# Expert products in another order of passes, and a last stage with two load queues and four buffers

## The chip, the cores and the metric

The kernel runs on one core of one Trainium2 chip. The metric is the device time of one execution in microseconds (us). Times given for the kernel are medians of several executions; the profile is one further execution.

## The reference, cut to what matters

A language-model tower of two layers runs over 16 x 512 tokens with 192 features. The change touches its last part, a mixture of experts with a residual:

```python
x = layernorm(hidden_states, ln_gamma, ln_beta)
tokens = x.reshape(-1, D)                       # 8192 x 192
probs = softmax(tokens @ router_w)              # 8 experts
topw, topi = top_k(probs, 2)                    # two experts a token
...
h = silu(einsum('td,edf->etf', tokens, w1))     # w1: 8 x 192 x 768
y = einsum('etf,efd->etd', h, w2)               # w2: 8 x 768 x 192
out = einsum('te,etd->td', gates, y)
return residual + out
```

Everything is float32. The kernel computes an expert only for the tokens that chose it: 2 x 8192 token-expert pairs, sorted by expert into groups of 256 rows, and each expert's last group filled up with empty rows, at most 72 groups in all.

## The kernel before, in words

The tower's earlier stages (tokens, neighbourhood attention, dense layer, set attention, routing) come first and are not touched. Two functions are.

**The expert products, `slot_products` (L2606 to L2830).** A loop over the 72 groups. Each engine runs its own program and the engines meet at semaphores; the order of the work is written out by hand.

- POOL gathers the 256 rows of a group from memory with indirect DMAs (L2684), and scatters the group's result rows back (L2700).
- ACT copies the last 64 features of each row a second time (L2785), so that after the transpose they lie on partitions 0 to 63 and on 64 to 127.
- TensorE turns the rows (`turn_x`, L2723, four transposes into `turned_ps`), and VectorE scales them out of PSUM into `xT` (`scale`, L2809).
- TensorE's `first` makes the 768 hidden values in six blocks of 128, called m. The 192 features are contracted in two pieces: 128 rows in a full pass (L2737) and 64 rows in a half-height pass (L2740). Even m take the half pass on rows 0 to 63 and odd m on rows 64 to 127. Each float32 product is two passes in the trace. Before, `first` goes by pairs p = 0, 1, 2: two full products, then their two 64-row products, and `hid_ps` holds two pairs in four banks.
- ACT applies silu to one pair at a time (`function`, L2780), into `hid`.
- TensorE's `second` (L2750) multiplies `hid` with w2 into `out_ps`, and VectorE copies that to `y` (`copy`, L2817).
- SP loads w2 (L2652) and w1 (L2646, and L2649 for the 64 rows) of a later group's expert into the buffer of the same parity.

TensorE's order in the loop is `first(g+1)`, `turn_x(g+2)`, `second(g)`. `turned_ps` and `out_ps` have two banks each, one for each parity of the group.

**The last stage, `combine_experts` (L2833 to L2878).** 16 groups of 512 tokens. SP loads the two result rows of each token (L2846, two DMAs of 384 KB a group, n = 0 and n = 1) into one of two buffers, when VectorE has used that buffer's contents. VectorE multiplies by the gates and adds to `H` (L2870, eight instructions a group), and ACT stores the finished group (L2877).

Of the kernel before, what the change touches and what calls it, by code (L numbers as in the profile page):

```python
# [25 lines left out]
P = 128  # L26
# [2579 lines left out]
def slot_products(nc, idn, gamma, beta, w1, w2, hidden, tokens, results, group_expert, x_rows, y_rows):  # L2606
# [5 lines left out]
    with ExitStack() as part:  # L2612
# [11 lines left out]
        hid_ps = pt.ps("hid_ps", [P, 4, 2, GROUP_ROWS])  # L2624
        turned_ps = pt.ps("turned_ps", [P, 2, 2, GROUP_ROWS])
        out_ps = pt.ps("out_ps", [P, 2, SEQ])
# [10 lines left out]
        with nc.Block() as block:  # L2637
# [77 lines left out]
            def _(pe):  # L2715
                def turn_x(g, j, turn):
                    pe.wait_ge(gathered[j], turn * (16 * SK) + 16 * SK)
                    pe.wait_ge(doubled, g + 1)
                    if not (isinstance(g, int) and g < 2):
                        pe.wait_ge(turned_copied, g - 1)  # L2720
                    for n in range(2):
                        for k in range(SK):
                            last = pe.transpose(turned_ps[:, j % 2, n, P * k:P * k + P], x[:, j, k, P * n:P * n + P], idn[:, :])  # L2723
                    last.then_inc(turned_done, 1)

                def first(g, j, pair):

                    c = j % 2
                    pe.wait_ge(w1_in[c], pair * 48 + 48)
                    pe.wait_ge(turned_copied, g + 1)  # L2730
                    for p in range(HALVES):
                        at = (j * HALVES + p) % 2
                        if not (isinstance(g, int) and g * HALVES + p < 2):
                            pe.wait_ge(func_done, g * HALVES + (p - 1))
                        for odd in range(2):
                            m = 2 * p + odd
                            pe.matmul(hid_ps[:, 2 * at + odd, 0, :], w1_sb[:, c, P * m:P * m + P], xT[:, c, 0, :], start=True, stop=False)  # L2737
                        for odd in range(2):
                            half = slice(REST * odd, REST * odd + REST)
                            pe.matmul(hid_ps[:, 2 * at + odd, 0, :], w1_rest[half, c, p, :], xT[half, c, 1, :],  # L2740
                                      start=False, stop=True).then_inc(hid_done, 1)

                def second(g, c, pair):
                    pe.wait_ge(w2_in[c], pair * 16 + 16)
                    pe.wait_ge(func_done, g * HALVES + HALVES)
                    if not (isinstance(g, int) and g < 2):
                        pe.wait_ge(out_copied, g - 1)
                    for k in range(SK):
                        for m in range(M):
                            last = pe.matmul(out_ps[:, c, D * k:D * k + D], hid[:, c, m, P * k:P * k + P],  # L2750
                                             w2_sb[:, c, m, :], start=(m == 0), stop=(m == M - 1))
# [20 lines left out]
            def _(act):  # L2772
                def function(g, j):
# [3 lines left out]
                    for p in range(HALVES):  # L2777
                        act.wait_ge(hid_done, g * M + (2 * p + 2))
                        at = 2 * ((j * HALVES + p) % 2)
                        act.activation(hid[:, c, 2 * p:2 * p + 2, :], hid_ps[:, at:at + 2, 0, :], ACT.Silu).then_inc(func_done, 1)  # L2780
# [21 lines left out]
            def _(dve):  # L2802
                def scale(g, c):
# [4 lines left out]
                    for n in range(2):  # L2808
                        last = dve.tensor_scalar(xT[:, c, n, :], turned_ps[:, c, n, :], affine[:, n, 0:1], affine[:, n, 1:2],  # L2809
# [3 lines left out]
                def copy(g, c, pair):  # L2813
# [3 lines left out]
                    dve.tensor_copy(y[:, c, :, :].rearrange("p k d -> p (k d)"), out_ps[:, c, 0:SK * D]).then_inc(out_copied, 1)  # L2817
# [15 lines left out]
def combine_experts(nc, H, gates, y_rows, rows_out, stored):  # L2833

    with ExitStack() as part:
        pt = Store(nc, part, "combine")
        y = pt.sb("y", [P, 2, 2, TT, D])
        loaded = [pt.sem("loaded_even"), pt.sem("loaded_odd")]
        added = pt.sem("added")
        with nc.Block() as block:  # L2840

            @block.sync
            def _(sp):
                def load(g, half):
                    for n in range(2):
                        sp.dma_start(y[:, half, n, :, :], y_rows[bass.ds(g * SEQ + n * TOKENS, SEQ), :].rearrange("(k p) d -> p k d", p=P)  # L2846
                                     ).then_inc(loaded[half], 16)

                load(0, 0)
                load(1, 1)  # L2850
                with sp.Fori(1, GROUPS // 2) as it:
                    for half in range(2):
                        g = it * 2 + half

                        sp.wait_ge(added, g * (2 * TT) - 2 * TT)
                        load(g, half)

            @block.vector
            def _(dve):
                with dve.Fori(0, GROUPS // 2) as it:  # L2860
                    for half in range(2):
                        g = it * 2 + half
                        dve.wait_ge(loaded[half], it * 32 + 32)
                        for n in range(2):
                            if n:
                                dve.wait_ge(added, g * (2 * TT) + TT)  # L2866
                            for k in range(TT):
                                t = bass.ds(g * TT + k, 1)
                                dst = H[:, t, :].rearrange("p t d -> p (t d)")
                                dve.scalar_tensor_tensor(dst, y[:, half, n, k, :], gates[:, n, t], dst, ALU.mult, ALU.add).then_inc(added, 1)  # L2870
# [309 lines left out]
```

## Time and profile before

| | |
|---|---|
| median of 3 executions | 4828.72 us (4823.44 to 4838.06) |
| the profiled execution's own time | 4832.13 us |
| its span (first to last instruction) | 4830.3 us |
| TensorE, VectorE, ACT, POOL busy | 85%, 59%, 45%, 23% of the span |
| mean granted TensorE clock | 0.91 of 2.4 GHz |
| expert products, from 4050 us to 4754 us | TensorE busy 678.29 of 704 us |
| last stage, from 4754 us to the end | VectorE busy 44.92 us, TensorE idle |

The busy shares are averages over many stages with different limits; what an edit is worth is read in the stage that it lies in. "PE" is TensorE's matrix work and "PEld" the loading of its weights, which overlaps PE. "SPq" and "ACTq" are DMAs that SP and ACT issue.

### The profile page before, as it was taken

To read this page: it belongs to the slowest core of one execution; us is meant where nothing else is said; L and a number is where in the kernel's file an instruction comes from. 1 tells how busy PE (TensorE), PEld (TensorE's weight loads), DVE (VectorE), ACT (ScalarE), POOL (GpSimd) and SP (SyncE) were. 2 spreads that over 40 slices of the span, in tenths; PEclk is the share of its full clock that TensorE was granted. 3 is DMA by queue.
4 is the path that set the end of the run, shared out by engine and by line. 5 is a ranking of instruction groups with operands and counts; after the bars stand their busy time and mean duration, and the time that the engine had idled before them with its cause. 6 is when DMAs were issued, how large, how long until landed. Compare 5 with 4: busy or idle time off the path is not lost. (4 is left out here: it accounts for less than half of the span.)

```text
span 4830.3 us, 75042 instructions
## 1 busy us (share of the span) xinstructions
PE 4085.4 (85%) x21194; PEld 2131.2 (44%) x21194; DVE 2837.1 (59%) x5008; ACT 2157.3 (45%) x4552; POOL 1106.3 (23%) x1378
## 2 busy tenths in 40 slices
PE   4769999997599999884888869979999878999992
PEld 3323333333223333342266646634444465777772
DVE  3978888836888888546144433257778766111114
ACT  2536666634456666532166622145556530222220
POOL 5730000004700000002022210012222141444440
PEclk8879999998789999995599989989999958999996
DMA  7642222203622222000001110054444212555566
GB/s 87 175 130 79 76 76 77 71 0 91 183 74 78 76 77 79 27 0 7 2 3 49 26 36 0 3 101 81 87 81 84 54 59 68 166 166 168 169 169 190
DMA packets 464509, 389.62 MB, mean 81 GB/s; under 512 B 67453, under 2 KB 420912, under 8 KB 464368
## 3 DMA queue, kind: packets, MB, share of 16 engines
q1 hardware_dynamic: 439024, 346.98, 27.3%
q0 software_dynamic: 16896, 34.63, 3.5%
q10 hardware_dynamic: 8448, 6.29, 0.4%
q8 instruction: 69, 1.13, 0.1%
q14 instruction: 72, 0.59, 0.0%
HBM read 282.70 MB, written 103.83 MB: 80 GB/s over the span
## 5 line engine op out<-in xcount | busy, mean ns | idle before, releaser
L798 DVE TENSOR_REDUCE att_neg_max<-att_s_ps 128x1 f32<-128x512 f32 x1536 | 995.7, 686 | 197.4 <-PE att_s_ps L612 190.5
L740 ACT ACTIVATE att_probs<-att_st_ps 128x1024 f32<-128x1024 f32 x768 | 749.9, 1016 | 406.8 <-PE att_st_ps L675 406.8
L612 PE MATMUL att_s_ps<-main_H 96*128 96x512 bf16 x1536 | 556.2, 395 | 100.4 <-DVE att_neg_max L798 61.8
L675 PE MATMUL att_st_ps<-main_H 99*128 99x512 bf16 x1536 | 460.4, 382 | 14.0 <-issue 6.6
L656 PE MATMUL att_o_ps<-att_probs,att_v_sb 128*32 128x512 f32 x3072 | 410.9, 607 | 1.4 <-ACT att_probs L740 1.4
L612 PEld LDWEIGHTS att_s_ps<-main_H 96*128 96x128 bf16 x1536 | 132.9, 97 | 613.9 <-DVE att_neg_max L798 507.7
L773 POOL CAST att_max_parts<-att_neg_max 128x16 bf16<-128x16 f32 x96 | 19.0, 198 | 1216.0 <-DVE att_neg_max L798 1216.0
L2750 PE MATMUL slots_out_ps<-slots_w,slots_hid 128*128 128x192 f32 x1728 | 292.7, 326 | 0.0
L2809 DVE TENSOR_SCALAR slots_xT<-slots_turned_ps,slots_affine 128x256 f32<-128x256 f32 x144 | 71.7, 540 | 373.6 <-PE slots_turned_ps L2723 373.6
L2750 PEld LDWEIGHTS slots_out_ps<-slots_w,slots_hid 128*128 128x128 f32 x1728 | 279.1, 190 | 0.3 <-issue 0.3
L915 PE MATMUL dense_out_ps<-dense_staged,tok_wf 128*128 128x512 f32 x576 | 251.4, 599 | 16.0 <-ACT dense_staged L902 16.0
L2780 ACT ACTIVATE slots_hid<-slots_hid_ps 128x512 f32<-128x512 f32 x216 | 129.1, 598 | 279.4 <-PE slots_hid_ps L2740 279.4
L2381 ACT ACTIVATE sets_probs<-sets_logits,sets_less_high 128x17 f32<-128x17 f32 (+3 forms) x768 | 239.8, 320 | 8.0 <-DVE sets_less_high L2481 7.9
L2454 DVE TENSOR_TENSOR sets_outer<-sets_rep_ps,sets_v_rep 128x2048 f32<-128x2048 f32 x96 | 218.7, 2278 | 38.3 <-PE sets_rep_ps L2201 28.6
L2737 PE MATMUL slots_hid_ps<-slots_xT,slots_w 128*128 128x256 f32 x864 | 237.7, 398 | 0.0
L476 PE MATMUL proj_v_ps<-tok_wv,proj_staged 128*128 128x384 f32 x256 | 128.9, 665 | 100.8 <-DVE proj_v_sb L509 100.8
L2700 POOL DMA_INDIRECT y_rows<-slots_y,slots_index_out x144 | 142.3, 988 | 293.1 <-DVE slots_y L2817 269.6
L675 PEld LDWEIGHTS att_st_ps<-main_H 99*128 99x128 bf16 x1536 | 137.4, 98 | 121.4 <-ACT att_probs L740 33.5
L2142 POOL TENSOR_TENSOR sets_probs<-sets_probs,sets_recip 128x204 f32<-128x204 f32 (+1 forms) x64 | 106.2, 1659 | 358.3 <-DVE sets_recip L2487 358.3
L915 PEld LDWEIGHTS dense_out_ps<-dense_staged,tok_wf 128*128 128x128 f32 x576 | 110.7, 193 | 155.5 <-issue 155.5
L2737 PEld LDWEIGHTS slots_hid_ps<-slots_xT,slots_w 128*128 128x128 f32 x864 | 150.7, 190 | 59.5 <-issue 47.8
L2190 PE MATMUL sets_ring<-sets_xT,sets_wqkv 96*128 96x512 f32 x320 | 161.4, 630 | 4.1 <-DVE sets_tail L2491 3.4
(319 smaller groups left out, 7258.5 us busy)
## 6 DMA issues: line engine op xcount, KB each, us to landing
slots_w<-in_L_ffn_w_dram SPq DMA_DIRECT2D x72, 576.0 KB, 4.2
main_H<-q_parts SPq DMA_DIRECT2D x576, 64.0 KB, 2.2
main_H<-k_parts SPq DMA_DIRECT2D x576, 64.0 KB, 2.2
sets_v_rep<-v_rows SPq DMA_DIRECT2D x256, 128.0 KB, 4.6
slots_w<-in_L_ffn_w_dram SPq DMA_DIRECT2D x72, 384.0 KB, 4.3
v_rows<-proj_v_sb SPq DMA_DIRECT2D x96, 256.0 KB, 3.2
att_v_sb<-v_rows SPq DMA_DIRECT2D x96, 256.0 KB, 2.9
q_parts<-main_H SPq DMA_DIRECT2D x96, 192.0 KB, 2.3
```

Of the source, the lines that this page charges most:

```text
L612: pe.matmul(s_ps[:, m % 2, :], q_sb[0:96, s, h, P * q:P * q + P], k_sb[0:96, s, h, :], start=True, stop=True).then_inc(s_done, 1)
L656: last = pe.matmul(o_ps[PAD * h:PAD * h + PAD, :], v_sb[:, s, t, PAD * h:PAD * h + PAD], probs[:, t % 2, h, :], start=(t == 0), stop=(t == ...
L675: last = pe.matmul(st_ps[:, h, :], k_sb[0:ROWS, s, h, P * t:P * t + P], q_sb[0:ROWS, s, h, :], start=True, stop=True)
L740: act.activation(probs[:, t % 2, 2 * half:2 * half + 2, :], st_ps[:, 2 * half:2 * half + 2, :], ACT.Exp, scale=SCALE).then_inc(exp_done, 1)
L798: dve.tensor_reduce(neg_max[:, s % 2, h, q:q + 1], s_ps[:, m % 2, :], AX.X, ALU.max, negate=True).then_inc(s_read, 1)
L915: last = pe.matmul(out_ps[:, half, m, :], wf[:, g, P * m:P * m + P], staged[:, half, g, :], start=(g == 0), stop=(g == NG - 1))
L2190: last = pe.matmul(to, wqkv[:, c, n, :], xT[:, c, :], start=(c == 0), stop=(c == 1))
L2381: last = act.activation(probs[:, q, h, 0:w], logits[:, q % 2, h, 0:w], ACT.Exp, bias=less_high[:, q % 2, h:h + 1], accum_out=density[:, q, ...
L2454: dve.tensor_tensor(outer[:, r % 2, :, :], rep_ps[:, :, :], v_rep[:, r // 2, :, :], ALU.mult).then_inc(outer_done, 1)
L2700: pool.indirect_dma_start(y_rows[:, :], bass.IndirectOffsetOnAxis(ap=index_out[:, c, k:k + 1].bitcast(U32), axis=0), y[:, c, k, :], None). ...
L2737: pe.matmul(hid_ps[:, 2 * at + odd, 0, :], w1_sb[:, c, P * m:P * m + P], xT[:, c, 0, :], start=True, stop=False)
L2750: last = pe.matmul(out_ps[:, c, D * k:D * k + D], hid[:, c, m, P * k:P * k + P], w2_sb[:, c, m, :], start=(m == 0), stop=(m == M - 1))
```

## The change

In `slot_products`, `first` now makes six full products one after another and then six 64-row products in a row, as three pairs on the two halves of the array. For this `hid_ps` grows to six banks, and `turned_ps` and `out_ps` shrink to one bank each, so the waits on `turned_copied`, `func_done` and `out_copied` now ask for the group just before. In `combine_experts` there are four buffers in place of two, n = 0 is loaded by SP and n = 1 by POOL, VectorE waits for each half by itself, and all loops are unrolled.

```diff
@@ -2621,9 +2621,9 @@
         xT = pt.sb("xT", [P, 2, 2, GROUP_ROWS])
         hid = pt.sb("hid", [P, 2, M, GROUP_ROWS])
         y = pt.sb("y", [P, 2, SK, D])
-        hid_ps = pt.ps("hid_ps", [P, 4, 2, GROUP_ROWS])
-        turned_ps = pt.ps("turned_ps", [P, 2, 2, GROUP_ROWS])
-        out_ps = pt.ps("out_ps", [P, 2, SEQ])
+        hid_ps = pt.ps("hid_ps", [P, M, 2, GROUP_ROWS])
+        turned_ps = pt.ps("turned_ps", [P, 2, GROUP_ROWS])
+        out_ps = pt.ps("out_ps", [P, SEQ])
         w1_in = [pt.sem("w1_in_even"), pt.sem("w1_in_odd")]
         w2_in = [pt.sem("w2_in_even"), pt.sem("w2_in_odd")]
         gathered = [pt.sem(f"gathered{n}") for n in range(4)]
@@ -2716,11 +2716,11 @@
                 def turn_x(g, j, turn):
                     pe.wait_ge(gathered[j], turn * (16 * SK) + 16 * SK)
                     pe.wait_ge(doubled, g + 1)
-                    if not (isinstance(g, int) and g < 2):
-                        pe.wait_ge(turned_copied, g - 1)
+                    if not (isinstance(g, int) and g == 0):
+                        pe.wait_ge(turned_copied, g)
                     for n in range(2):
                         for k in range(SK):
-                            last = pe.transpose(turned_ps[:, j % 2, n, P * k:P * k + P], x[:, j, k, P * n:P * n + P], idn[:, :])
+                            last = pe.transpose(turned_ps[:, n, P * k:P * k + P], x[:, j, k, P * n:P * n + P], idn[:, :])
                     last.then_inc(turned_done, 1)
 
                 def first(g, j, pair):
@@ -2728,26 +2728,22 @@
                     c = j % 2
                     pe.wait_ge(w1_in[c], pair * 48 + 48)
                     pe.wait_ge(turned_copied, g + 1)
-                    for p in range(HALVES):
-                        at = (j * HALVES + p) % 2
-                        if not (isinstance(g, int) and g * HALVES + p < 2):
-                            pe.wait_ge(func_done, g * HALVES + (p - 1))
-                        for odd in range(2):
-                            m = 2 * p + odd
-                            pe.matmul(hid_ps[:, 2 * at + odd, 0, :], w1_sb[:, c, P * m:P * m + P], xT[:, c, 0, :], start=True, stop=False)
-                        for odd in range(2):
-                            half = slice(REST * odd, REST * odd + REST)
-                            pe.matmul(hid_ps[:, 2 * at + odd, 0, :], w1_rest[half, c, p, :], xT[half, c, 1, :],
-                                      start=False, stop=True).then_inc(hid_done, 1)
+                    for m in range(M):
+                        if m % 2 == 0 and not (isinstance(g, int) and g == 0):
+                            pe.wait_ge(func_done, g * HALVES + (m // 2 - HALVES + 1))
+                        pe.matmul(hid_ps[:, m, 0, :], w1_sb[:, c, P * m:P * m + P], xT[:, c, 0, :], start=True, stop=False)
+                    for m in range(M):
+                        half = slice(REST * (m % 2), REST * (m % 2) + REST)
+                        pe.matmul(hid_ps[:, m, 0, :], w1_rest[half, c, m // 2, :], xT[half, c, 1, :], start=False, stop=True).then_inc(hid_done, 1)
 
                 def second(g, c, pair):
                     pe.wait_ge(w2_in[c], pair * 16 + 16)
                     pe.wait_ge(func_done, g * HALVES + HALVES)
-                    if not (isinstance(g, int) and g < 2):
-                        pe.wait_ge(out_copied, g - 1)
+                    if not (isinstance(g, int) and g == 0):
+                        pe.wait_ge(out_copied, g)
                     for k in range(SK):
                         for m in range(M):
-                            last = pe.matmul(out_ps[:, c, D * k:D * k + D], hid[:, c, m, P * k:P * k + P],
+                            last = pe.matmul(out_ps[:, D * k:D * k + D], hid[:, c, m, P * k:P * k + P],
                                              w2_sb[:, c, m, :], start=(m == 0), stop=(m == M - 1))
                     last.then_inc(out_done, 1)
 
@@ -2776,8 +2772,7 @@
                         act.wait_ge(out_done, g - 1)
                     for p in range(HALVES):
                         act.wait_ge(hid_done, g * M + (2 * p + 2))
-                        at = 2 * ((j * HALVES + p) % 2)
-                        act.activation(hid[:, c, 2 * p:2 * p + 2, :], hid_ps[:, at:at + 2, 0, :], ACT.Silu).then_inc(func_done, 1)
+                        act.activation(hid[:, c, 2 * p:2 * p + 2, :], hid_ps[:, 2 * p:2 * p + 2, 0, :], ACT.Silu).then_inc(func_done, 1)
 
                 def double(g, j, turn):
 
@@ -2806,7 +2801,7 @@
                         dve.wait_ge(hid_done, g * M - M)
                     dve.sem_inc(scaling, 1)
                     for n in range(2):
-                        last = dve.tensor_scalar(xT[:, c, n, :], turned_ps[:, c, n, :], affine[:, n, 0:1], affine[:, n, 1:2],
+                        last = dve.tensor_scalar(xT[:, c, n, :], turned_ps[:, n, :], affine[:, n, 0:1], affine[:, n, 1:2],
                                                  ALU.mult, ALU.add)
                     last.then_inc(turned_copied, 1)
 
@@ -2814,7 +2809,7 @@
                     dve.wait_ge(out_done, g + 1)
                     if not isinstance(pair, int) or pair:
                         dve.wait_ge(stored[c], pair * (16 * SK))
-                    dve.tensor_copy(y[:, c, :, :].rearrange("p k d -> p (k d)"), out_ps[:, c, 0:SK * D]).then_inc(out_copied, 1)
+                    dve.tensor_copy(y[:, c, :, :].rearrange("p k d -> p (k d)"), out_ps[:, 0:SK * D]).then_inc(out_copied, 1)
 
                 dve.wait_ge(affine_in, 16 * 6)
                 scale(0, 0)
@@ -2832,42 +2827,43 @@
 
 def combine_experts(nc, H, gates, y_rows, rows_out, stored):
 
+
+    AHEAD = 4
     with ExitStack() as part:
         pt = Store(nc, part, "combine")
-        y = pt.sb("y", [P, 2, 2, TT, D])
-        loaded = [pt.sem("loaded_even"), pt.sem("loaded_odd")]
+        y = pt.sb("y", [P, AHEAD, 2, TT, D])
+        loaded = [[pt.sem(f"loaded{c}_{n}") for n in range(2)] for c in range(AHEAD)]
         added = pt.sem("added")
         with nc.Block() as block:
 
+            def load(eng, g, n):
+                c = g % AHEAD
+                if g >= AHEAD:
+                    eng.wait_ge(added, (g - AHEAD) * (2 * TT) + (n + 1) * TT)
+                eng.dma_start(y[:, c, n, :, :], y_rows[g * SEQ + n * TOKENS:g * SEQ + n * TOKENS + SEQ, :].rearrange("(k p) d -> p k d", p=P)
+                              ).then_inc(loaded[c][n], 16)
+
             @block.sync
             def _(sp):
-                def load(g, half):
-                    for n in range(2):
-                        sp.dma_start(y[:, half, n, :, :], y_rows[bass.ds(g * SEQ + n * TOKENS, SEQ), :].rearrange("(k p) d -> p k d", p=P)
-                                     ).then_inc(loaded[half], 16)
-
-                load(0, 0)
-                load(1, 1)
-                with sp.Fori(1, GROUPS // 2) as it:
-                    for half in range(2):
-                        g = it * 2 + half
-
-                        sp.wait_ge(added, g * (2 * TT) - 2 * TT)
-                        load(g, half)
+                for g in range(GROUPS):
+                    load(sp, g, 0)
+
+            @block.gpsimd
+            def _(pool):
+                for g in range(GROUPS):
+                    load(pool, g, 1)
 
             @block.vector
             def _(dve):
-                with dve.Fori(0, GROUPS // 2) as it:
-                    for half in range(2):
-                        g = it * 2 + half
-                        dve.wait_ge(loaded[half], it * 32 + 32)
-                        for n in range(2):
-                            if n:
-                                dve.wait_ge(added, g * (2 * TT) + TT)
-                            for k in range(TT):
-                                t = bass.ds(g * TT + k, 1)
-                                dst = H[:, t, :].rearrange("p t d -> p (t d)")
-                                dve.scalar_tensor_tensor(dst, y[:, half, n, k, :], gates[:, n, t], dst, ALU.mult, ALU.add).then_inc(added, 1)
+                for g in range(GROUPS):
+                    c = g % AHEAD
+                    for n in range(2):
+                        dve.wait_ge(loaded[c][n], 16 * (g // AHEAD + 1))
+                        if n:
+                            dve.wait_ge(added, g * (2 * TT) + TT)
+                        for k in range(TT):
+                            t = g * TT + k
+                            dve.scalar_tensor_tensor(H[:, t, :], y[:, c, n, k, :], gates[:, n, t:t + 1], H[:, t, :], ALU.mult, ALU.add).then_inc(added, 1)
 
             @block.scalar
             def _(act):
```

## Rows read from the trace of the kernel before

**Rows 1.** Stretches: us, then each engine busy (x instructions), clock, DMA share, GB/s.

```profile
4050.00:4754.00 704.00, 678.29 (x3750) 522.24 (x3748) 116.00 (x230) 152.52 (x289) 312.68 (x432) 0.98 0.56 161
4754.00:4831.00 77.00, 0.00 (x0) 0.00 (x0) 44.92 (x128) 0.00 (x0) 0.00 (x0) 0.50 0.78 245
```

**Rows 2.** Timeline of TensorE over one group: start us, us, instructions.

```profile
4307.10 1.03 PE L2737 MATMUL slots_hid_ps<-slots_xT,slots_w 128*128 128x256 f32 x4
4308.06 0.70 PE L2740 MATMUL slots_hid_ps<-slots_xT,slots_w_rest 64*128 64x256 f32 x4
4308.69 1.13 PE L2737 MATMUL slots_hid_ps<-slots_xT,slots_w 128*128 128x256 f32 x4
4309.75 0.70 PE L2740 MATMUL slots_hid_ps<-slots_xT,slots_w_rest 64*128 64x256 f32 x4
...
4312.08 0.66 PE L2723 MATMUL slots_turned_ps<-main_idn,slots_x 128*128 128x128 f32 x4
...
4316.47 0.38 PE L2737 MATMUL slots_hid_ps<-slots_xT,slots_w 128*128 128x256 f32 x1
```

**Rows 3.** Waits, 4050 to 4750 us: total us, times, longest.

```profile
PEld slots_hid_ps L2740 <- issue: 72.0, 216, 0.7
...
PEld slots_hid_ps L2737 <- issue: 47.8, 144, 0.4
```

**Rows 4.** Timeline of TensorE in an earlier stage: 64-row passes in a row.

```profile
3500.80 0.58 PE L2224 MATMUL sets_ring<-sets_k_diag,sets_qkv 64*128 64x184 f32 x2
3501.22 0.28 PE L2225 MATMUL sets_ring<-sets_heads_a,sets_q_tail 64*128 64x4 f32 x2
```

**Rows 5.** Timeline of VectorE, then ACT, in the groups of rows 2.

```profile
4303.63 1.00 DVE L2809 TENSOR_SCALAR slots_xT<-slots_turned_ps,slots_affine 128x256 f32<-128x256 f32 x2 [5.14 <-PE slots_turned_ps L2723]
4307.40 0.56 DVE L2817 COPY slots_y<-slots_out_ps 128x384 f32<-128x384 f32 x1 [2.77 <-PE slots_out_ps L2750]
...
4312.22 0.60 ACT L2780 ACTIVATE slots_hid<-slots_hid_ps 128x512 f32<-128x512 f32 x1 [1.09 <-PE slots_hid_ps L2740]
```

**Rows 6.** Timeline of SP, and the landing of its 64-row weights.

```profile
4316.67 0.39 SPq L2652 DMA_DIRECT2D slots_w<-in_L_ffn_w_dram  x1
...
4318.81 1.31 SPq L2649 DMA_DIRECT2D slots_w_rest<-in_L_ffn_w_dram  x2
...
DMA to landing us min/median/max: 3.6/4.2/4.8
```

**Rows 7.** Timeline of TensorE at the end of the expert products.

```profile
4733.78 8.07 PE L2750 MATMUL slots_out_ps<-slots_w,slots_hid 128*128 128x192 f32 x48
```

**Rows 8.** Timeline of POOL, same groups.

```profile
4303.96 0.97 POOL L2684 DMA_INDIRECT slots_x<-x_rows,slots_index  x1 [0.30 <-issue]
...
4308.79 0.99 POOL L2700 DMA_INDIRECT y_rows<-slots_y,slots_index_out  x1 [3.67 <-DVE slots_y L2817]
4310.09 0.98 POOL L2700 DMA_INDIRECT y_rows<-slots_y,slots_index_out  x1 [0.30 <-issue]
```

**Rows 9.** Chain that ended last, in the last stage: start us, us, what.

```profile
4754.42 0.39 SPq L2846
...
4783.30 0.37 SPq L2846
...
4792.61 0.37 SPq L2846
...
4826.94 0.33 DVE main_H L2870
```

**Rows 10.** Timeline of VectorE at the start of the last stage.

```profile
4759.39 1.41 DVE L2870 SCALAR_TENSOR_TENSOR main_H<-combine_y,experts_gates,main_H 128x192 f32 x4 [16.95 <-DMA combine_y<-y_rows]
4760.95 2.72 DVE L2870 SCALAR_TENSOR_TENSOR main_H<-combine_y,experts_gates,main_H 128x192 f32 x8 [0.15 <-DVE main_H L2870]
4763.82 1.41 DVE L2870 SCALAR_TENSOR_TENSOR main_H<-combine_y,experts_gates,main_H 128x192 f32 x4 [0.15 <-DVE main_H L2870]
```

**Rows 11.** DMA packets and issues, 4752 to 4831 us.

```profile
DMA packets 25344, 18.88 MB, mean 239 GB/s; under 512 B 768, under 2 KB 25344, under 8 KB 25344
...
combine_y<-y_rows SPq DMA_DIRECT2D x32, 384.0 KB, 4.5
```

**Rows 12.** Stretches of 2 us, columns as in rows 1.

```profile
4756.00:4758.00 2.00, 0.00 (x0) 0.00 (x0) 0.00 (x0) 0.00 (x0) 0.00 (x0) 0.50 1.01 334
...
4782.00:4784.00 2.00, 0.00 (x0) 0.00 (x0) 1.13 (x4) 0.00 (x0) 0.00 (x0) 0.50 1.09 368
```

## The prediction, made before the changed kernel ran

> **What bounds the kernel now.** First the engines by stretch [rows 1]. In the expert products, from 4050 to 4754 us, TensorE is busy 678 of 704 us at a granted clock of 0.98; no other engine reaches half of that, and the DMA share is 0.56. There the time is TensorE's, and only what shortens TensorE's own sequence counts. After 4754 TensorE does nothing: VectorE works 45 of 77 us and the DMA engines show 0.78. So the two parts of the change lie in two stages with two different limits, and their gains add.
>
> Next the timeline of one group [rows 2]. A group takes 9.37 us (4307.10 to 4316.47), and `first` 4.98 of it (4307.10 to 4312.08). One full pass lasts 0.38 us, and four that begin in a row span 1.03, so passes follow each other every (1.03 - 0.38) / 3 = 0.217 us. The block of four that comes after a 64-row block spans 1.13: 0.10 more, since its first weights are loaded in the open. From the first full pass to the first 64-row pass 0.96 go by, where four passes need 0.87: 0.09 lost at the change. The four 64-row passes take 0.63 until the next block. That is less than 4 x 0.217 = 0.87, so the two halves of the array work side by side, and more than the 2 x 0.217 = 0.43 which two pairs of passes need: 0.20 lost again, a load in the open and an emptying. The waits say the same from the weights' side [rows 3]: before each of the 216 64-row blocks the weight loader idles 0.33 us on nothing but issue, and 144 times, two a group, before a full block that follows one.
>
> In the last stage the chain of waits goes in a ring [rows 9]: VectorE frees a buffer, SP issues its refill, the refill lands, VectorE adds. Two groups take 9.31 us (4783.30 to 4792.61), while VectorE needs only 2.87 a group when the data is there (4760.95 to 4763.82) [rows 10]. It is bound by having two buffers.
>
> **Part one: the order of passes.** The products stay the same, 12 full passes and 12 64-row passes a group; what goes is the changes between the two kinds, from six a group to two. After the change `first` is 12 x 0.217 = 2.60, plus 0.09 at the change, plus 0.10 for the first 64-row weights, plus six steps of two passes side by side, 6 x 0.217 = 1.30, plus 0.10 at the way out: 4.19 us against 4.98. That is 0.79 a group, and 72 x 0.79 = 57 us.
>
> The unknown is what a pair costs that follows another pair; `first` never does that before. Lower end: nothing, as above. Upper end: each pair keeps its whole 0.63, so `first` is 2.60 + 0.09 + 3 x 0.63 = 4.58 and the gain 0.40 a group, 29 us. The nearest row is an earlier stage where two 64-row passes of 184 columns are followed by two with other weights on the same half [rows 4]. The first pair of passes begins at 3500.80 and the next at 3501.22, 0.42 later: two passes of 184 columns take 2 x 184/256 x 0.217 = 0.31, plus the one open load of 0.10, and nothing between. I take the lower end.
> The Trainium skill (TensorEngine Tiling (Array Packing), Key Properties) holds that a change of tiling mode drains TensorE while a change of tile within the mode does not. By it the sum is 57; were each pair drained, 29.
>
> What the smaller PSUM buffers now wait for, one by one. `second` waits for VectorE's copy of the group before: 0.56 us [rows 5], behind which `first` and `turn_x` give over 4 us of cover. `turn_x` waits for the scaling of the group before: 1.00 us, under a `second` of about 4. `first` waits for the silu of the group before: ACT now gets its three pairs close together, 3 x 0.60 with some waiting, some 2.3 us after the first pair, and has `turn_x` and `second`, over 4 us, for it. All three are free in the loop. They are not free at its ends. The last two `second` run without a gap now [rows 7] and will have the copy between them: 4307.40 + 0.56 is 0.86 after the point at which the next work began in rows 2 (4307.10), with the restart 1.0 us. And `first` of groups 0 and 1 stand next to each other, so the second may wait for silu: 0 to 1 us, I take 0.3.
>
> Shorter groups also bring the next weights closer. SP issues w2 only when `second` is over, then w1, then its 64-row part; the later of the two 64-row DMAs starts about 4319.5 and lands 4.2 later, at most 4.8: 4324.3 [rows 6]. `first` of that group begins at 4316.47 + 9.37 = 4325.84, and after the change 0.79 sooner, 4325.05. The weights stay in time, by 0.7 at worst. POOL waits 3.67 us a group for VectorE's copy before it scatters [rows 8], so it has the 0.79 to give.
>
> Part one: -57 + 1.3 = -55.7 us, bounds -57 and -27.
>
> **Part two: the last stage.** It moves 18.88 MB [rows 11]. Where nothing waits the DMA engines move 368 GB/s, and 334 when only loads run [rows 12]. The first load is issued at 4754.42 [rows 9]. With four buffers the loads run on from 4756; the first store can start when group 0 is added, about 4762.3 (4760.95 and half of 2.72) [rows 10]. Until then 6.3 x 0.334 = 2.1 MB, and the other 16.8 MB take 45.6 us at 368: 4807.9. VectorE's 16 x 2.87 = 45.9 from its start near 4759.4 ends at 4805.3, just inside. After the last load come the adds of a half, 1.4, and the last store: the span ends 3.0 after the last add (4826.94 + 0.33 to 4830.3) [rows 9]. That gives 4812.3 without any slack; the full rate will not hold at each moment, and at 95% of it the end is 4814.7. I take 4815.3, a gain of 15 us; the most is 18.
>
> The unknown is POOL's price for a plain load of 512 rows, of which this trace has none. Its indirect DMAs of 128 rows take 0.98 and 0.30 until the next [rows 8]. Lower end: the same for 512 rows, 1.28. Upper end: four times the work, 4 x 0.98 + 0.30 = 4.22. POOL sets the pace above 2.87, VectorE's own. At 4.22 the sixteenth load starts at 4754.4 + 15 x 4.22 = 4817.7, lands 4.5 later [rows 11], and with 1.4 and 3.0 the end is 4826.6, a gain of 4. I take 2.0, closer to the lower end, as a plain load needs no row number for each row.
> The Trainium skill speaks against the second queue (DMA: Bandwidth & Descriptors, Issuing engines are not separate DMA queues): DMAs of all issuing engines share the same engines, and a second issuer only saves issue time. By it the 15 us come from the buffers alone; the sum is the same.
>
> Unrolling takes the loop ends away. VectorE goes from one group to the next within the 2.72 of eight instructions [rows 10], so they cost nothing now and nothing is gained.
>
> **Sum.** -55.7 - 15 = -70.7. The profiled execution took 4832.1, so 4761.4; the median of the runs is 3.4 lower, so 4758.
>
> **The rivals.**
> - *POOL paces the last stage* (price above 2.87): gain there 0 to 8 instead of 15, total 4765 to 4773. For it: 512 rows are four times those of the rows. Chance 0.15.
> - *Each pair drains by itself*: 29 instead of 57, 4786. Against it: rows 4. Chance 0.08.
> - *w1 lands late*: the margin of 0.7 is thin. If each group lost 0.2, 14 us, 4772. Chance 0.04.
> - *VectorE's adds hold up POOL's issuing.* If POOL got on only between adds, 16 x 2.0 of POOL and 45.9 of VectorE would follow one another: 78 us and 3.0, an end at 4835 in place of 4830.3, total about 4778. Against it: a POOL issue of 0.97 under VectorE's scaling (4303.96, VectorE from 4303.63 to 4304.63) is as short as one without (0.98 at 4310.09) [rows 5, 8]. Chance 0.04. The Trainium skill (SBUF — State Buffer, SBUF: two separate sides) names this as the "DVE blocks DMA" trap, for VectorE instructions that lock the shared port; the rows have no such pair of instructions for the adds.
> - *Slower: six 64-row products in a row do not pair up.* If the halves worked in turn, the block would be 12 x 0.217 + 0.20 = 2.80, `first` 5.49, 0.51 more than before, 37 us in 72 groups; with the other terms +23, 4852. It decides from a block of 2.5 us on, where it eats all of part two. Against it: the pairs do overlap in rows 2, written in the same order, even before odd. Chance 0.03.
> - *No change*: both stages bound by what the edit leaves alone; rows 1 speak against it. Chance 0.01.
>
> **How the numbers follow.** The forecast holds 0.65; its own range is 4750 to 4764, from a last-stage gain of 18 to one of 8 and 2 us of noise. The range goes from 4748 to 4786 to take in POOL's price, late weights and drained pairs; the slow case and no change stay outside. A difference of 0.3% is about what a measurement of this kernel can tell. Faster 0.95, within 0.3% 0.02, slower 0.03.
>
> **What would show it.** Group to group 8.58 us instead of 9.37; the weight loader's issue waits before full passes of `first` gone, those before 64-row passes 72 times instead of 216; 64-row blocks of twelve in about 1.5 us; TensorE without waits in the loop, and about 1 us between the last two `second`. In the last stage VectorE's groups every 2.9 to 3.2 us, the DMA share near 1, POOL's loads shorter than 2.87 each. Wrong would be: a block above 2 us, TensorE waiting for w1 or for silu, or VectorE waiting for the n = 1 halves.

## The result and the profile after

The changed kernel takes 4756.15 us (median of four executions, 4751.84 to 4760.59), the kernel before in the same comparison 4831.06. The ratio is 0.9844, with a 95% interval of 0.983 to 0.9857: 1.6% faster, some 75 us. The forecast was 4758, from 4748 to 4786. The profiled execution took 4756.78 us, with a span of 4755.0.

The timeline of TensorE over one group of the changed kernel answers to [rows 2].

```profile
4305.61 2.75 PE L2734 MATMUL slots_hid_ps<-slots_xT,slots_w 128*128 128x256 f32 x12
4308.29 1.57 PE L2737 MATMUL slots_hid_ps<-slots_xT,slots_w_rest 64*128 64x256 f32 x12
4309.79 0.66 PE L2723 MATMUL slots_turned_ps<-main_idn,slots_x 128*128 128x128 f32 x4
4310.28 4.07 PE L2746 MATMUL slots_out_ps<-slots_w,slots_hid 128*128 128x192 f32 x24
4314.19 2.75 PE L2734 MATMUL slots_hid_ps<-slots_xT,slots_w 128*128 128x256 f32 x12
```

`first` now goes from 4305.61 to 4309.79, 4.18 us (4.19 was forecast, 4.98 before), its 64-row block takes 1.50, and a group takes 8.58 (4305.61 to 4314.19) instead of 9.37.

The waits from 4050 to 4690 us (total us, times, longest), against [rows 3]:

```profile
PEld slots_hid_ps L2737 <- issue: 23.9, 72, 0.3
...
PE slots_out_ps L2746 <- DVE slots_y L2812: 0.7, 1, 0.7
PEld slots_hid_ps L2734 <- issue: 0.6, 2, 0.3
```

The weight loader's pauses before 64-row blocks are down from 216 to 72, and those before full blocks from 144 to 2. The one wait for VectorE's copy lies at the end, between the last two `second`, as the timeline of TensorE there shows:

```profile
4678.59 4.17 PE L2746 MATMUL slots_out_ps<-slots_w,slots_hid 128*128 128x192 f32 x24
4683.49 4.14 PE L2746 MATMUL slots_out_ps<-slots_w,slots_hid 128*128 128x192 f32 x24 [0.74 <-DVE slots_y L2812]
```

The two begin 4.90 us apart, where a `second` takes 3.9 (4310.28 to 4314.19): 1.0 us lost, as forecast.

The two stages as stretches, columns as in [rows 1]:

```profile
4050.00:4700.00 650.00, 623.03 (x3756) 547.82 (x3756) 117.47 (x236) 136.86 (x289) 311.88 (x432) 0.98 0.61 174
4700.00:4755.00 55.00, 0.00 (x0) 0.00 (x0) 44.06 (x128) 0.00 (x0) 12.07 (x16) 0.50 1.00 343
```

In the last stage the DMA share is 1.00 and the rate 343 GB/s, where [rows 1] had 0.78 and 245. The timelines of SP, POOL and VectorE there, in part:

```profile
4700.18 39.05 SPq L2843 DMA_DIRECT2D combine_y<-y_rows  x16
4700.68 3.09 POOL L2843 DMA_DIRECT2D combine_y<-y_rows  x4 [9.42 <-PEq L2837]
4703.75 1.40 DVE L2866 SCALAR_TENSOR_TENSOR main_H<-combine_y,experts_gates,main_H 128x192 f32<-128x192 f32 x4 [15.53 <-DMA combine_y<-y_rows]
4706.22 2.72 DVE L2866 SCALAR_TENSOR_TENSOR main_H<-combine_y,experts_gates,main_H 128x192 f32<-128x192 f32 x8 [1.06 <-DMA combine_y<-y_rows]
...
4709.11 18.36 DVE L2866 SCALAR_TENSOR_TENSOR main_H<-combine_y,experts_gates,main_H 128x192 f32<-128x192 f32 x52 [0.17 <-DMA combine_y<-y_rows]
4710.81 0.75 POOL L2843 DMA_DIRECT2D combine_y<-y_rows  x1 [2.14 <-DVE main_H L2866]
...
4728.11 2.91 DVE L2866 SCALAR_TENSOR_TENSOR main_H<-combine_y,experts_gates,main_H 128x192 f32<-128x192 f32 x8 [0.65 <-DMA combine_y<-y_rows]
```

VectorE starts 3.57 us after the first load is issued, not 4.97 as before (4754.42 [rows 9] to 4759.39 [rows 10]), because it waits for each half by itself. Counted in halves of four adds, its waits of 1.06 and 0.17 us stand before n = 1 of groups 0 and 1. It then runs 52 adds through without a wait, and the four waits after that, 0.65 at most, stand before n = 0. POOL's first four loads take 3.09 us to issue, 0.77 each, and those that it issues while VectorE adds take 0.75.

The stages can be told apart by three events: the first gather of POOL, its last scatter, and the first load of the last stage. From the gather to the scatter, 688.8 us became 633.0 (4057.32 to 4690.29), 55.8 less. From the first load to the end of the span, 75.9 (4754.42 to 4830.3) became 54.8 (4700.18 to 4755.0), 21.1 less. The 9.89 us between are the same in both. That makes 76.9. The rest of the span, ahead of the first gather, differs by 1.6 us the other way; over all runs of this study that gather lies anywhere from 4046.6 to 4059.8. So the small differences below are read from stage lengths, not from the whole time. Stage lengths scatter too: the changed last stage takes 54.8 to 55.8 us in the five traces that have it unaltered, and the product stage of before 688.8 and 690.8 in two. A difference of less than 1 us between two single traces says nothing.

### The profile page after: what moved, and what is told of

The parts are those of the page before. It is cut to its first block and busy times, and to the rows that moved or that the text cites. A ratio compares the mean times of both kernels' runs of the same rounds, so it can differ in the third digit from the quotient of the medians.

```text
span 4755.0 us, 74788 instructions
## 1 busy us (share of the span) xinstructions
PE 4029.8 (85%) x21194; PEld 2157.3 (45%) x21194; DVE 2832.1 (60%) x5008; ACT 2141.3 (45%) x4552; POOL 1119.5 (24%) x1394
## 3 DMA queue, kind: packets, MB, share of 16 engines
q10 hardware_dynamic: 8448, 6.29, 0.4%
## 5 line engine op out<-in xcount | busy, mean ns | idle before, releaser
L2775 ACT ACTIVATE slots_hid<-slots_hid_ps 128x512 f32<-128x512 f32 x216 | 113.4, 599 | 193.2 <-PE slots_hid_ps L2737 193.2
L2734 PE MATMUL slots_hid_ps<-slots_xT,slots_w 128*128 128x256 f32 x864 | 199.5, 381 | 0.0
L2734 PEld LDWEIGHTS slots_hid_ps<-slots_xT,slots_w 128*128 128x128 f32 x864 | 162.9, 191 | 19.5 <-issue 0.6
```

What stands on the lines that cost most here:

```text
L2734: pe.matmul(hid_ps[:, m, 0, :], w1_sb[:, c, P * m:P * m + P], xT[:, c, 0, :], start=True, stop=False)
```

## The experiments

**The two parts alone.** First the new order of passes with `combine_experts` as before, then the new last stage with `slot_products` as before.

```diff
 # changed kernel, first experiment
-def combine_experts(...)      # four buffers, two queues, unrolled
+def combine_experts(...)      # as before: two buffers, SP alone, loops
 # changed kernel, second experiment
-def slot_products(...)        # six full, three pairs; single banks
+def slot_products(...)        # as before: pair by pair; double banks
```

> The new order of passes with the old last stage. Theory: the two parts lie in two stages and add, so this gains what the product stage lost in the changed kernel's trace, 72 x 0.79 less about 2, some 54 us (about 4775 where before is 4830), groups every 8.58 us, and the last stage still 76 us long. Rival: part of the 54 us came from the last stage's queue change (a shorter wait between the stages), then the gain is under 50 us.

> The old order of passes with the new last stage. Theory: the parts add, so this gains the 21 us by which the last stage was shorter in the changed kernel's trace (55 us from the first load to the end instead of 76), with groups every 9.37 us. Rival: the last stage is only shorter behind shorter groups; then the gain is under 15 us.

The first took 4768.77 us against 4822.01, ratio 0.9884 (0.9869 to 0.9899), with a product stage of 632.3 us and a last stage of 74.4. The second took 4805.6, ratio 0.9958 (0.9945 to 0.9972), with stages of 690.8 and 55.8. The ratios lose 1.16% and 0.42%, together 1.58%, where both at once lose 1.56%: within the intervals the parts add. The whole time of the second fell by 16.4 us only, not by 21, but its last stage was 20.1 us shorter; its product stage, whose code is that of before, was 2.0 longer, all of it ahead of the first `second`.

**One queue, and two buffers.** The two halves of the last stage's change, each undone.

```diff
 # third experiment: all loads on SP
+                    load(sp, g, 1)
-            def _(pool):
-                for g in range(GROUPS):
-                    load(pool, g, 1)
 # fourth experiment
-    AHEAD = 4
+    AHEAD = 2
```

> The changed kernel with all 32 loads of the last stage issued by SP, four buffers kept. Theory (buffers): the gain is the buffers' alone, since the two issuers share the 16 DMA engines; the last stage stays at 55 us, within 1. Rival (packets): POOL's loads go in larger packets that move more bytes in the same engine time (4608 bytes in about 180 ns against 768 in 36 to 38), so without them the rate falls back to the 368 GB/s seen before and the last stage takes 57 to 59 us, near the 4815 less 4754 that was forecast.

> The changed kernel with two queues but two buffers. Theory (buffers): nearly the whole gain of the last stage goes back, 70 to 75 us instead of 55; only the halves' separate waits help a little. Rival (queues): the second queue lets the halves load side by side, and the stage stays under 60 us.

With four buffers on one queue the last stage takes 56.7 us, with two buffers on two queues 68.1. From 75.9, four buffers with the separate waits and the unrolled loops bring 19.2 on one queue, and the second queue the last 1.9, known to about 1 us. On two queues, two buffers more bring 13.3 by themselves. Beside two buffers the rest of the change brings 7.8, more than the theory said, and is far from the under 60 of its rival. In the third experiment neither answer's number came true: 56.7 lies past the theory's 56 and just short of the rival's 57. The DMA view of the third experiment, in 40 slices from 4690 to 4758 us:

```profile
DMA  0002999999999999999999999999999999170000
GB/s 0 0 0 36 331 317 293 349 321 350 370 373 370 371 371 371 372 369 372 370 371 370 370 371 370 371 371 372 366 370 370 372 370 302 54 231 0 0 0 0
```

On one queue the rate sits at 366 to 373 GB/s, about the 368 of [rows 12]. The same view of the changed kernel, from 4696 to 4756 us:

```profile
DMA  0003999999999999999999999999999999999170
GB/s 0 0 0 49 346 356 312 345 322 324 320 391 390 371 394 373 407 366 406 364 408 364 403 373 396 370 410 364 405 366 409 356 396 375 370 372 341 36 242 0
...
q1 hardware_dynamic: 8448, 6.29, 32.7%
q10 hardware_dynamic: 8448, 6.29, 31.2%
q0 software_dynamic: 1792, 6.29, 27.6%
```

It swings up to 410. SP's queue q1 and POOL's q0 carry the same 6.29 MB, q1 in 8448 packets and q0 in 1792, and q0 keeps the engines less long, 27.6% against 32.7%. That is the rival's mechanism, and it may be behind the 1.9 us. But no run varies the size of the packets alone, and SP's issuing differs as well. The issues of SP's loads (ns, shortest, median and longest) in the changed kernel, then in the third experiment:

```profile
L2843 SPq DMA_DIRECT2D combine_y<-y_rows x16: 359/360/508, 4700.2 to 4738.9; - x16
L2843 SPq DMA_DIRECT2D combine_y<-y_rows x32: 382/1480/2082, 4695.2 to 4737.8; - x32
```

With all loads on SP, issues are held back from the sixth load on, 1.48 us in the median of all instead of 0.36, and by the landing times never more than six loads are out at once.

The Trainium skill (DMA: Bandwidth & Descriptors, Issuing engines are not separate DMA queues) says that a second issuer only saves issue time. That holds for 19.2 of the 21.1 us, which need no second queue. Whether the other 1.9 are issue time or come from the larger packets, these runs do not separate.

**The price of a change of kind.** The passes of a group in two blocks, and the 64-row products in an order in which neighbours share a half.

```diff
 # fifth experiment, in first
-                    for m in range(M):                 # six full, then six 64-row
+                    for ms in (range(4), range(4, M)): # four full, four 64-row; two full, two 64-row
 # sixth experiment, the 64-row loop
-                    for m in range(M):
+                    for m in (0, 2, 4, 1, 3, 5):
 # and silu waits for all six
-                        act.wait_ge(hid_done, g * M + (2 * p + 2))
+                        act.wait_ge(hid_done, g * M + M)
```

> The changed kernel with the passes of a group in two blocks: four full and two pairs, then two full and one pair. Theory (a fixed price for each change of kind): two more changes a group at 0.20 each, groups every 8.98 us instead of 8.58, 29 us in 72 groups. Rival (the price is that of short blocks, for the next weights can't be loaded ahead in time): only the short block pays, about 8.78.

> The changed kernel with the six 64-row products in the order 0, 2, 4, 1, 3, 5, so that neighbours lie on the same half of the array; silu waits for all six. Theory (a half starts early only if its pass is among the next few in the order written): most of the side-by-side work is lost, the block takes up to 12 x 0.217 + 0.2 = 2.8 us instead of 1.50, groups every 9.2 to 9.9 us, as slow as before the change or slower. Rival (TensorE sorts the whole block by halves): groups stay at 8.58.

The fifth, by its timeline of TensorE:

```profile
4300.83 1.89 PE L2735 MATMUL slots_hid_ps<-slots_xT,slots_w 128*128 128x256 f32 x8
4302.65 1.13 PE L2738 MATMUL slots_hid_ps<-slots_xT,slots_w_rest 64*128 64x256 f32 x8
4303.72 1.13 PE L2735 MATMUL slots_hid_ps<-slots_xT,slots_w 128*128 128x256 f32 x4
4304.78 0.70 PE L2738 MATMUL slots_hid_ps<-slots_xT,slots_w_rest 64*128 64x256 f32 x4
...
4309.81 1.89 PE L2735 MATMUL slots_hid_ps<-slots_xT,slots_w 128*128 128x256 f32 x8
```

A group takes 8.98 us, as the fixed price says: 0.40 for two changes, with blocks of four and of eight passes as with the changed kernel's blocks of twelve. One pair by itself takes 0.63 (4304.78 to 4305.41, where the transposes begin), two pairs in a row 1.07 (4302.65 to 4303.72): the second pair costs 0.44, its two steps of 0.217 and nothing else.

The sixth, by its timeline of TensorE:

```profile
4309.15 2.75 PE L2734 MATMUL slots_hid_ps<-slots_xT,slots_w 128*128 128x256 f32 x12
4311.83 2.10 PE L2737 MATMUL slots_hid_ps<-slots_xT,slots_w_rest 64*128 64x256 f32 x12
4313.86 0.66 PE L2723 MATMUL slots_turned_ps<-main_idn,slots_x 128*128 128x128 f32 x4
...
4318.26 2.11 PE L2734 MATMUL slots_hid_ps<-slots_xT,slots_w 128*128 128x256 f32 x9
```

The block takes 2.03 us (4311.83 to 4313.86) instead of 1.50, and a group 9.11 (4309.15 to 4318.26). Its beginning by stretches, of the 64-row line alone (us, then TensorE and its weight loader busy with counts, clock, DMA):

```profile
4311.83:4312.14 0.31, 0.31 (x1) 0.29 (x2) 1.00 1.07 367
```

One pass runs alone for 0.31 us. The changed kernel has two from the start, by the same view (TensorE without the loader):

```profile
4308.28:4308.50 0.22, 0.21 (x2) 1.00 1.08 370
```

By the starts of the single passes in the trace, product 1 begins 0.54 us after product 0, together with product 2 and ahead of product 4, which is written before it; from there on both halves run without a gap. (Which pass belongs to which product is read from the order and the spacing of the records.) So neither answer is right as it stood. TensorE doesn't sort the whole block by halves, but it does start a product ahead of the written order: with nothing side by side the block would take 12 x 0.217 + 0.2 = 2.8. The late start, 2.5 of the 0.217 steps, is the lost 0.53. Even in this bad order a group is shorter than the 9.37 of before, and the product stage takes 671.9 us against 688.8.

**More for POOL.** All loads on POOL, and, in the ninth experiment, the stores too, with the last group's result in the bank of the turned rows.

```diff
 # seventh experiment
-            @block.sync        # load(sp, g, 0)
             @block.gpsimd
             def _(pool):
                 for g in range(GROUPS):
+                    load(pool, g, 0)
                     load(pool, g, 1)
 # ninth experiment, besides
-            @block.scalar      # act.dma_start(out_tiles...)
+                    pool.dma_start(out_tiles...)   # after the two loads of group g + 4
-                        pe.wait_ge(out_copied, g)
+                        # not for the last group, whose product goes into turned_ps
```

> The changed kernel with all 32 loads of the last stage issued by POOL, four buffers. Theory (packets): larger packets for all loads save another 2 us as the step from one SP queue to two did, so 53 us from the first load to the end, with VectorE's adds then close to the bound. Rival (queues share the engines and POOL's issue costs more than SP's): no gain or a loss of up to 3, 55 to 58.

> The changed kernel with all loads and stores of the last stage issued by POOL, and with the last group's result put into the bank of the turned rows, so that the last product waits for no copy. Theory: the products end 1 us sooner (no pause before the last one), and with large packets on the stores too the last stage is bound by VectorE's 46 us of adds, 51 to 53 us from the first load to the end instead of 55; together 3 us, too little to tell from noise in the whole time. Rival: one queue for loads and stores makes the stores of finished groups stand behind loads, and the stage stays at 54 to 57.

With all loads on POOL the last stage took 54.2 us, but began 0.5 later, as POOL gets to its first load later: no gain. VectorE, the waits show, had almost nothing left to wait for once it had begun:

```profile
DVE main_H L2862 <- DMA combine_y<-y_rows: 16.7, 2, 16.4
```

(16.4 of the 16.7 is the wait for the first load.) VectorE's last add ended 49.7 us after the first load, 51.7 in the changed kernel, but the span ended 4.6 us after it instead of 3.1: what VectorE won went into the stores. Their time to landing, the last row of the DMA issues, is 13.8 us, with 9.6 in the changed kernel:

```profile
combine_y<-y_rows POOLq DMA_DIRECT2D x32, 384.0 KB, 6.6
out_dram<-main_H ACTq DMA_DIRECT2D x16, 384.0 KB, 13.8
```

With the stores on POOL as well the stage took 58.7, its rival's case, a little past the 57 given for it. All its packets are large, and yet its rate, 318 to 397 GB/s, is no higher than the changed kernel's, so large packets alone do not make the stage short. The last product's pause did go: the last two `second` begin 4.0 us apart (4677.05 and 4681.05), and the product stage took 631.8 against 633.1 for the changed kernel in the same comparison. In the whole time the two can't be told apart: 4754.45 us, ratio 0.985 (0.9837 to 0.9864) to before, and 4754.28 for the changed kernel, ratio 0.9851 (0.9836 to 0.9866).

> The changed kernel once more, beside the version with all on POOL on the same chip: about 4755, its product stage 633 us and its last stage 55 us again within 1 us each. If the last stage differs by more than 2 us from the first profile, the small differences among the queue experiments can't be read.

Its last stage was 54.9 us and its product stage 633.1, each within 0.2 of the first profile. The experiments found no version that beats the changed kernel measurably.

**More buffers, and the halves swapped.**

```diff
 # eighth; tenth, with all loads on SP as in the third
-    AHEAD = 4
+    AHEAD = 8
 # eleventh
-                    load(sp, g, 0)
+                    load(sp, g, 1)
-                    load(pool, g, 1)
+                    load(pool, g, 0)
```

> The changed kernel with eight buffers in the last stage. Theory: with four buffers the DMA engines are already full, so no more than 1 us is to be had, 54 to 55 us. Rival: the buffers still hold the loads back, then VectorE's waits inside the stage go and it ends 3 us sooner.

> Eight buffers with all loads on SP's queue. Theory (favoured queue): eight buffers on two queues took 59 us because POOL's large packets ran ahead with n = 1 halves and starved the n = 0 halves that VectorE needed first; on one queue, in order, this can't be, and the stage takes 56 to 57 us as with four buffers on one queue. Rival (too many loads ahead hold up the stores): 58 to 60 us here too.

> The changed kernel with n = 0 loaded by POOL and n = 1 by SP, four buffers. Theory (favoured queue): the half that VectorE needs second is now the late one; VectorE waits before n = 1 instead of n = 0, and the stage stays within 1 us of 55. Rival (only issue order counts): VectorE's waits stay where they are, or the stage gets 2 us longer since POOL's first load starts 0.5 us after SP's.

Eight buffers took 59.3 us, worse than four by 4.5; neither the theory nor its rival had this. VectorE's timeline shows two waits in the middle:

```profile
4702.80 4.23 DVE L2866 SCALAR_TENSOR_TENSOR main_H<-combine_y,experts_gates,main_H 128x192 f32<-128x192 f32 x12 [0.16 <-DMA combine_y<-y_rows]
4709.73 2.92 DVE L2866 SCALAR_TENSOR_TENSOR main_H<-combine_y,experts_gates,main_H 128x192 f32<-128x192 f32 x8 [2.70 <-DMA combine_y<-y_rows]
4716.01 34.16 DVE L2866 SCALAR_TENSOR_TENSOR main_H<-combine_y,experts_gates,main_H 128x192 f32<-128x192 f32 x96 [3.36 <-DMA combine_y<-y_rows]
```

The DMA issues (KB each, us to landing) say whose loads were late:

```profile
combine_y<-y_rows SPq DMA_DIRECT2D x16, 384.0 KB, 14.0
combine_y<-y_rows POOLq DMA_DIRECT2D x16, 384.0 KB, 8.4
```

The waits of 2.70 and 3.36 come after 24 and 32 adds, before n = 0 of groups 3 and 4, and n = 0 is what SP loads. SP's loads take 14.0 us to land, POOL's 8.4. The first row below is one of SP's loads, from the chain of waits; the second gives SP's issues in the tenth experiment, to be held against those above:

```profile
4696.63 22.34 DMA combine_y<-y_rows
...
L2843 SPq DMA_DIRECT2D combine_y<-y_rows x32: 383/1450/2717, 4692.5 to 4735.7; - x32
```

SP's load issued at 4696.63 landed at 4718.97; by the landing times, eight loads that POOL issued after it landed before it. So the halves that VectorE needs next are overtaken by halves that it needs later. That larger packets let POOL's loads through is an explanation that no run tests by itself. On one queue eight buffers took 57.2, close to the 56.7 of four. This is as the theory of the favoured queue says, but it does not clear the buffers: SP's issues were held back alike, 1.45 us in the median against 1.48, again never more than six loads were out at once, and the additional buffers never came into use. What eight loads ahead cost without overtaking stays open.

With the halves swapped the stage took 55.2, within 1 us as expected. The waits followed the theory in part: POOL's first load, now n = 0, let VectorE start only 6.0 us after the first issue, then 108 adds ran without a wait, and the one wait left, 0.77 us, stands before n = 1 of group 13.

## Why the prediction was right

*The price of the passes* was right in size and in place: 0.79 a group, a period of 8.58, 64-row blocks of 1.50. The disputed term, a pair behind a pair, is 0.44, the lower end, in the fifth experiment; the drained pair's 0.63 is only found where a pair stands alone between full passes. The product stage as a whole lost 55.8 us where -55.7 stood in the sum, the 1.0 at the end included; that they agree to 0.1 is chance, as the stretch ahead of the first `second` varies by up to 2 us from trace to trace. The 0.3 for silu at the start was not lost: the second `first` takes 4.27 us (4073.76 to 4078.03), the 4.18 of the loop and one open load of 0.10. The trace agrees with the rule of the Trainium skill that was weighed there (TensorEngine Tiling (Array Packing), Key Properties), that a change of tiling mode drains TensorE and a change of tile within the mode does not: changes of mode cost 0.20 each, changes of tile within the mode nothing that shows.

*The waits of the single banks* cost nothing in the loop, as argued: between 4110 and 4650 us TensorE waits for no engine. *The next weights* came nearer than forecast. The 64-row part takes up to 5.5 us to land, where 4.8 was the most before and 0.7 the margin. One group of the 72 took 8.77 instead of 8.58, from `second` to `second`, and there the weight loader's timeline has a pause before the first full block:

```profile
4133.97 2.02 PEld L2734 LDWEIGHTS slots_hid_ps<-slots_xT,slots_w 128*128 128x128 f32 x10 [0.23 <-issue]
```

The last 64-row weights of that group landed at 4133.86, by the trace's semaphore events, 0.1 before it goes on. So the rival of late weights came true for 0.2 us, once, and in none of the nine other traces with this order.

*The last stage* was right in mechanism and mis-sized: 15 forecast, 21.1 measured, past the 18 that the text called the most. "At 95% of it the end is 4814.7" is one part of it: the rate held on one queue, and the third experiment's 56.7 is even 1.2 below the 57.9 (4754.4 to 4812.3) that the text gave for the case without slack. VectorE's earlier start, which the sum had at 4759.4 as before, is 1.4 us sooner. The other part is the 1.9 of the second queue, which the sum had at nothing; its cause stays open, as said. POOL's price, taken as 2.0 between 1.28 and 4.22, is 0.77, below the lower end, so the rival in which POOL sets the pace did not come about, nor did the one in which VectorE's adds hold up POOL's issuing: the four loads in the free and those under the adds take 0.75 to 0.82 alike. One sign that the text gave for being wrong did show: VectorE waited for n = 1 halves, 1.2 us in all, in groups 0 and 1 only.

*The slower rival* put the case of halves in turn at 2.80 a block. The sixth experiment, which asks for it, gets 2.03, and the kernel stays faster than before. The 37 us of that rival are not reached even in this order.

*The total* came out closer than its parts. For the profiled execution the forecast was 4761.4 and the time 4756.78, 4.6 less: the last stage was 6.1 shorter than in the sum, and the rest of the span ahead of the first gather 1.6 longer. The forecast then took 3.4 off for the median, where the changed kernel's profile lies 0.6 above its own. That the median came within 1.9 us of 4758 is in this part luck.

## What to carry to other kernels

Count the changes between kinds of passes, not only the passes: here two changes cost 0.40 us beside passes of 0.217, four were removable a group, and regrouping paid 56 us for the price of PSUM banks whose second copy the order of the work did not need. When a stage alternates between loading and using two buffers, add buffers before queues, and stop where the DMA engines are full: past that, here with eight buffers, a second queue let loads that nobody needed yet run ahead of those that were awaited. Before reading a run with more buffers, look at the issues too: if they are held back, the buffers are not in use. Where a stage is a hundredth of the kernel, judge variants by stage lengths in the trace, and know how far these scatter.

## What the runs showed of the hardware that was not expected

- TensorE started a 64-row product on a free half ahead of the written order, but not at once: with three products of the other half written ahead of it, it began 0.54 us into the block, with the second of them and ahead of the third, and the block lost 2.5 steps of 0.217.
- A plain load of 512 rows of 768 bytes costs POOL 0.75 us to issue, less than its indirect load of 128 rows (0.97 [rows 8]).
- POOL's loads need a fifth of the packets of SP's for the same bytes (1792 against 8448) and 27.6% of the engines' time against 32.7%, and they get ahead of SP's loads (22.34 us to landing for one with eight buffers) and of ACT's stores (13.8 us to landing where all loads were POOL's).
- SP's queue had at most six of these loads out at once; from the sixth on an issue took about 1.5 us in the median, not 0.36.
